# Attention loop of a two-layer local transformer: merged rotary products, a swapped sum, fewer reciprocals, a new order of the loop

## The diff under test

- The cosine and the sine product of q (and of k) become one VectorE operation over a tile with both halves, `qk_cs`. The halves of a head are no longer exchanged as VectorE reads them for the sine product; GpSimd's sum reads the sine product with the halves exchanged, and the tables are laid out for that.
- One reciprocal takes four heads' row sums instead of two.
- The order of the operations inside `step` is another one on each engine; the heads are masked and exponentiated in another order; the output projection and the addition of its rows come with a lag of four steps instead of three, so that there is one more draining step.
- In step 0 TensorE projects v ahead of turning k. In layer 1 the input of block 0 is turned and copied out earlier in the previous feed-forward, and the last part of that feed-forward's W2 product comes behind the projections of k and q; ScalarE and VectorE have the matching parts (`next_hi`, `next_lo`).

```diff
 # GpSimd
                 def add_up(b, which):
...
-                    pool.tensor_tensor(qk_cos[:, which], qk_cos[:, which], qk_sin[:, which], ALU.add).then_inc(z_ready[which], 1)
+                    z, other = (qk_cs[:, a, which].rearrange("p (h a d) -> p h a d", a=2, d=DH // 2) for a in range(2))
+                    pool.tensor_tensor(z, z, other[:, :, ::-1, :], ALU.add).then_inc(z_ready[which], 1)
 # TensorE
                 def step(n, i):
-                    if live(n, 1):
-                        turn_qk(n - 1, 0)
                     if live(n, 0):
                         transposes(n)
-                    if live(n, 3):
-                        project_out(n - 3)
+                    if live(n, 4):
+                        project_out(n - 4)
                     if live(n, 0):
                         project(n, 1, qk_raw[1])
...
                         turn_probs(n - 2, 3)
+                        values(n - 2, 0)
                         values(n - 2, 1)
-                        values(n - 2, 0)
                         values(n - 2, 2)
                         values(n - 2, 3)
                     if live(n, 1):
                         scores(n - 1, 1)
                     if live(n, 0):
-                        turn_qk(n, 1)
-                        project(n, 2, v_raw)
+                        if type(n) is int and n == 0:
+                            if lay:
+                                down(lay * NG - 1, FC - 1)
+                            pe.wait_ge(ffn_split, FIRST + SPLITS * lay)
+                            project(n, 2, v_raw)
+                            turn_qk(n, 1)
+                        else:
+                            turn_qk(n, 1)
+                            project(n, 2, v_raw)
+                        turn_qk(n, 0)
 
                 if lay:
+                    pe.wait_ge(act_ready, FC * (lay * NG - 1) + FC - 2)
+                    transposes(0, ahead=True)
                     down(lay * NG - 1, FC - 2)
-                    pe.wait_ge(act_ready, FC * (lay * NG - 1) + FC - 1)
-                    transposes(0, ahead=True)
-                    down(lay * NG - 1, FC - 1)
                     pe.wait_ge(act_ready, FC * lay * NG)
...
-                for n in range(NB, NB + 3):
+                for n in range(NB, NB + 4):
                     step(n, n % 2)
 # VectorE
-                def cosines(b, which):
-                def sines(b, which):
+                def rotations(b, which):
...
+                    dve.tensor_tensor(qk_cs[:, :, which].rearrange("p a (h d) -> p a h d", d=DH),
+                                      bank[:, which].rearrange("p (h d) -> p h d", d=DH)[:, None, :, :].broadcast_to([P, 2, HEADS, DH]),
+                                      rope[:, b % BPB, :, which][:, :, None, :].broadcast_to([P, 2, HEADS, DH]), ALU.mult).then_inc(rotated[which], 1)
...
-                    dve.reciprocal(pinv[:, 2 * p:2 * p + 2], psums[:, 2 * p:2 * p + 2]).then_inc(inverted, 1)
+                    dve.reciprocal(pinv[:, 2 * p:2 * p + 4], psums[:, 2 * p:2 * p + 4]).then_inc(inverted, 1)
...
                 def step(n, i):
+                    if live(n, 3):
+                        weigh(n - 3, 6)
+                    if live(n, 1):
+                        sums(n - 1, 1)
+                        rotations(n - 1, 1)
+                    if live(n, 2):
+                        hide(n - 2, 3, i)
+                        hide(n - 2, 0, i)
+                        hide(n - 2, 2, i)
+                        hide(n - 2, 1, i)
+                    if live(n, 1):
+                        rotations(n - 1, 0)
+                        normalise_k(n - 1)
+                        sums(n - 1, 0)
                     if live(n, 2):
                         hide(n - 2, 5, i)
+                        hide(n - 2, 7, i)
                         hide(n - 2, 4, i)
+                        hide(n - 2, 6, i)
                         inverses(n - 2, 0)
                     if live(n, 1):
+                        if type(n) is int and n == 1 and lay:
+                            add_up(lay * NG - 1, NG - 1)
                         k_lo(n - 1, 1 - i)
                     if live(n, 0):
                         lo(n)
                     if live(n, 2):
+                        weigh(n - 2, 2)
                         weigh(n - 2, 0)
                     if live(n, 1):
                         q_lo(n - 1)
+                    if live(n, 4):
+                        add_rows(n - 4)
                     if live(n, 2):
-                        inverses(n - 2, 1)
-                        inverses(n - 2, 3)
-                    if live(n, 3):
-                        add_rows(n - 3)
-                    if live(n, 2):
-                        weigh(n - 2, 2)
                         inverses(n - 2, 2)
-                        weigh(n - 2, 6)
...
                 step(NB, 0)
                 step(NB + 1, 1)
+                step(NB + 2, 0)
                 dve.wait_ge(hs_moved, moved_in(lay) + 48 * GB)
                 settle(dve)
                 norm_stats(n0, 0)
...
                 first_apply()
                 w1_rest(0)
-                step(NB + 2, 0)
+                step(NB + 3, 1)
                 w1_rest(1)
```

More of the change, by code:

```diff
@@ L261, in build @@
         waited = sem("waited")
-        HIDDEN = (1, 2, 3, 0, 6, 7, 5, 4)
-        EXPED = (1, 3, 0, 2, 6, 7, 5, 4)
-        INVERTED = (0, 1, 3, 2)
+        HIDDEN = (3, 0, 2, 1, 5, 7, 4, 6)
+        EXPED = (3, 0, 2, 1, 5, 7, 4, 6)
+        INVERTED = (0, 2)
         TURNED = (0, 1, 2, 3)
         P_OUT = (0, 1, 2, 3)
-        VALUED = (1, 0, 2, 3)
-        P_DVE = (0, 2, 6)
-        P_ACT = (1, 7, 5)
+        VALUED = (0, 1, 2, 3)
+        P_DVE = (2, 0, 6)
+        P_ACT = (1, 5, 7)
         P_POOL = (3, 4)
@@ L321, in build @@
         l_stat_step = sem("l_stat_step")
-        l_eps = sem("l_eps")
+        eps_step = sem("eps_step")
         l_rs = sem("l_rs")
@@ L451, in build @@
         f_step = sem("f_step")
-        f_eps = sem("f_eps")
         f_rs = sem("f_rs")
@@ L683, in _ @@
                 some = slice(g * GB, (g + 1) * GB)
-                inverse_root(l_mv[:, some, 1], l_rstd[:, some], 1e-5, l_stats, (g + 1) * GB, l_eps, g + 1, l_rs, GB)
+                inverse_root(l_mv[:, some, 1], l_rstd[:, some], 1e-5, l_stats, (g + 1) * GB, eps_step, g + 1, l_rs, GB)
             pool.iota(iota1[:], pattern=[[1, P]], base=1, channel_multiplier=0,
@@ L870, in next_mask @@
                 def next_mask(b):
-                    pool.wait_ge(masked, nth(HIDDEN, k0 + b, 4))
+                    pool.wait_ge(masked, nth(HIDDEN, k0 + b, 6))
                     settle(pool)
@@ L876, in step @@
                 def step(n, i):
+                    if live(n, 4):
+                        weigh(n - 4, 3)
+                        weigh(n - 4, 4)
+                    if live(n, 2):
+                        root(n - 2, 1, 2)
+                        add_up(n - 2, 1)
+                        add_up(n - 2, 0)
                     if live(n, 0):
                         stage_h(n)
+                    if live(n, 2):
+                        root(n - 2, 0, i)
                     if i == 0 and live(n, 4) and live(n, 2):
                         next_mask(n - 4)
-                    if live(n, 2):
-                        root(n - 2, 0, i)
-                    if live(n, 3):
-                        weigh(n - 3, 3)
-                        weigh(n - 3, 4)
-                    if live(n, 1):
-                        root(n - 1, 1, 2)
-                        add_up(n - 1, 1)
-                        add_up(n - 1, 0)
                 pool.tensor_copy(mask_even[:, 1], mask_tab[:, 0]).then_inc(mask_set, 1)
@@ L1177, in _, with hi @@
                 k0 = lay * NB
-                def hi(b):
-                    if not lay and type(b) is int and b == 0:
+                def hi(b, ahead=False):
+                    if not ahead and type(b) is int and b == 0:
                         return
@@ L1329, in values_out, with begin @@
                     act.activation(oT[:], bank[:, 7].rearrange("p (c t) -> p c t", t=P), ACT.Copy).then_inc(ot_ready, 1)
+                def begin():
+                    if lay:
+                        act.activation(warm[:], warm[:], ACT.Exp).then_inc(gate_exp, 1)
+                        act.wait_ge(w2_used, FC * NG * lay)
+                    clear()
                 def step(n, i):
+                    if live(n, 3):
+                        probs_out(n - 3, 3)
                     if live(n, 2):
-                        exponent(n - 2, 6)
+                        exponent(n - 2, 3)
+                        exponent(n - 2, 0)
+                        exponent(n - 2, 2)
+                        v_out(n - 2, i)
+                        exponent(n - 2, 1)
+                        exponent(n - 2, 5)
                     if live(n, 1):
+                        if type(n) is int and n == 1:
+                            begin()
```

(115 more changed lines are left out.)

125 lines of the change are left out of this document (33 added, 92 removed).

## What the kernel has to compute

```python
# DIM 256, HEADS 8, DIM_HEAD 64, WINDOW 128; x is (2, 2048, 256), 32 blocks of 128 rows in all
def _layer(x, wqkv, qs, ksc, wo, lg, lb, w1, b1, w2, b2):
    h = shift_token(x)
    q, k, v = jnp.split(h @ wqkv, 3, axis=-1)          # then split into heads
    q = l2norm(q) * qs
    k = l2norm(k) * ksc
    q, k = rotary_xpos(q, k)                           # q*cos*scale + rotate_half(q)*sin*scale, k with /scale
    o = local_attention(q, k, v)                       # softmax over this and the previous window
    x = x + o @ wo
    h = shift_token(x)
    h = (h - h.mean(-1, keepdims=True)) / jnp.sqrt(h.var(-1, keepdims=True) + 1e-05) * lg + lb
    a, g = jnp.split(h @ w1 + b1, 2, axis=-1)
    return x + (a * gelu(g)) @ w2 + b2
def rotate_half(x):
    x1, x2 = jnp.split(x, 2, axis=-1)
    return jnp.concatenate([-x2, x1], axis=-1)
```

## Baseline

| | before |
|---|---|
| time, median of 3 runs | 1545.92 us (1544.76 to 1546.83) |
| the profiled execution: its own time, its span | 1545.06 us, 1543.3 us |
| mean granted TensorE clock | 0.978 of full |
| TensorE busy | 1444.5 us (94% of the span) |
| VectorE busy | 1154.8 us (75%) |
| ScalarE busy | 1032.7 us (67%) |
| GpSimd busy | 791.2 us (51%) |
| chain that ended last, by engine | PE 78%, DVE 9%, ACT 5%, issue 4%, POOL 2%, DMA 1% |

### One profiled run, no edit

One profiled execution on the slowest core, in us unless ns is written; L12 is line 12 of the kernel. 1 busy time (PEld: TensorE's weight loads), 2 busy tenths in 40 slices (PEclk: granted clock), 3 DMA queues, 4 the chain that ended last, 5 costly groups with the idle time before them and its releaser, 6 DMA issues.

```text
span 1543.3 us, 35609 instructions
## 1 busy us (share of the span) xinstructions
PE 1444.5 (94%) x10243; PEld 1198.0 (78%) x10243; DVE 1154.8 (75%) x3321; ACT 1032.7 (67%) x2612; POOL 791.2 (51%) x971
## 2 busy tenths in 40 slices
PE   7899994899999999979999979999999999799996
PEld 6458883788888888858888858888888887687775
DVE  6763686888888888875666478888888887656664
ACT  5222575788888888864554468888888888355453
POOL 4003365666666666643323556666666664334442
PEclk9999997999999999999999999999999999899998
DMA  5001334100000000002000020000000000011211
GB/s 182 1 1 36 117 96 111 59 7 5 5 5 5 5 5 5 5 8 98 14 21 16 19 66 7 6 5 5 5 5 5 5 5 8 32 37 33 63 32 60
DMA packets 59312, 46.60 MB, mean 30 GB/s; under 512 B 13662, under 2 KB 56002, under 8 KB 59234
## 3 DMA queue, kind: packets, MB, share of 16 engines
q1 hardware_dynamic: 59234, 45.65, 10.0%
HBM read 26.24 MB, written 8.39 MB: 22 GB/s over the span
## 4 chain that ended last, share of the span: by engine, by line
PE 78%; DVE 9%; ACT 5%; issue 4%; POOL 2%; DMA 1%; DVEq 0%; ACTq 0%; SPq 0%; POOLq 0%
PE bank L2013 8%; PE bank L1981 8%; PE bank L1927 7%; PE bank L1940 7%; PE bank L1846 6%; PE bank L1848 6%; PE bank L1847 6%; PE bank L1874 4%; PE bank L2084 3%; PE bank L2085 3%; PE bank L2086 3%; PE bank L1695 2%; DVE act_full L2787 2%; PE bank L1771 2%; PE bank L1772 1%
## 5 line engine op out<-in xcount | busy, mean ns | idle before, releaser
L1283 ACT ACTIVATE prob<-prob,neg_max 128x256 f32<-128x256 f32 x512 | 258.3, 508 | 9.2 <-DVE neg_max L2598 6.3
L845 POOL TENSOR_TENSOR rnorm<-sumsq,neg_half 128x8 f32<-128x8 f32 x128 | 212.9, 1663 | 24.5 <-POOL sumsq L842 24.5
L859 POOL TENSOR_TENSOR qk_cos<-qk_cos,qk_sin 128x512 f32<-128x512 f32 x128 | 181.2, 1417 | 60.8 <-DVE qk_cos L2462 44.8
L1846 PE MATMUL bank<-wqkv_hi,hT_hi 128*128 128x512 f32 x384 | 174.4, 454 | 17.1 <-DVE hT_lo L2448 17.1
L2084 PE MATMUL bank<-h_hi,w_hi 128*128 128x512 f32 (+1 forms) x352 | 141.4, 402 | 16.7 <-POOL h_lo L906 16.7
L1848 PE MATMUL bank<-wqkv_hi,hT_lo 128*128 128x512 f32 x384 | 153.3, 399 | 0.0
L1426 ACT ACTIVATE act_hi<-act_full 128x512 fp32r<-128x512 f32 x96 | 60.7, 632 | 137.8 <-DVE act_full L2787 137.8
L1847 PE MATMUL bank<-wqkv_lo,hT_hi 128*128 128x512 f32 x384 | 152.2, 396 | 0.0
L1981 PE MATMUL bank<-ident,prob 128*128 128x128 f32 x1024 | 147.1, 276 | 3.1 <-DVE prob L2637 2.1
L2787 DVE SCALAR_TENSOR_TENSOR act_full<-bank,b_sb,gelu_sb 128x512 f32<-128x512 f32 x96 | 71.8, 747 | 94.8 <-ACT gelu_sb L1422 58.6
L1981 PEld LDWEIGHTS bank<-ident,prob 128*128 128x128 f32 x1024 | 117.7, 140 | 30.7 <-DVE prob L2637 3.4
(11 more groups left out here) (283 smaller groups left out, 4117.8 us busy)
## 6 DMA issues: line engine op xcount, KB each, us to landing
x_sb<-in_L_attn_hidden_states SPq DMA_DIRECT2D x8, 512.0 KB, 7.6
x_in<-in_L_attn_hidden_states SPq DMA_DIRECT2D x8, 512.0 KB, 4.9
x_scratch<-x_in SPq DMA_DIRECT2D x8, 512.0 KB, 3.1
f_x<-x_scratch SPq DMA_DIRECT2D x8, 512.0 KB, 4.6
out<-f_y SPq DMA_DIRECT2D x8, 512.0 KB, 3.2
raw<-in_L_ffn_w SPq DMA_DIRECT2D x6, 640.0 KB
hs<-x_sb SPq DMA_DIRECT2D x16, 224.0 KB
hs<-x_sb SPq DMA_DIRECT2D x64, 56.0 KB
```

Source lines behind the costliest of these rows:

```text
L845: pool.tensor_tensor(rnorm[:, part * HEADS:(part + 1) * HEADS], sumsq[:, which * HEADS:(which + 1) * HEADS], neg_half[:, 0:HEADS], ALU.pow ...
L859: pool.tensor_tensor(qk_cos[:, which], qk_cos[:, which], qk_sin[:, which], ALU.add).then_inc(z_ready[which], 1)
L1283: act.activation(prob[:, h], prob[:, h], ACT.Exp, bias=neg_max[:, h:h + 1], scale=-1.0, accum_out=psums[:, h:h + 1]).then_inc(exped, 1)
L1846: pe.matmul(bank[:, to], hT_hi[:, c], wqkv_hi[:, c, cols], start=(c == 0), stop=False)
```

## Timing with the edit

Change in run time: +0.51%.

The changed kernel takes 1553.96 us (median of 5 runs, 1551.96 to 1555.2) against 1545.92 us before: 8.0 us more, ratio 1.0051 with a 95% interval of 1.004 to 1.0062. The change costs time, although VectorE has less to do.

What follows compares the result with a forecast made beforehand. TensorE was taken to set the loop's pace, with 51.00 us of work in a 51 us stretch. 12 us lost at the attention's ends less 9 us gained at its starts, about 3 us up: 1548.5 us, range 1539 to 1557.

Steps and rivals of the forecast that it cites:

- The main cause: End of attention: the statistics follow block 30's late addition, starting 6 us later; 12 us lost in two layers.
- The loop keeps its step: Attention loop: TensorE sets the pace, its matmuls stay the same, merged operations only widen VectorE's slack; no time change.
- The feared rival: Every loop step: longer GpSimd sum, k late at TensorE, 0.12 us over some 60 steps, 1556 us; slower overall 0.40.
- The gain at the beginnings: Start of each layer's attention: v's projection moved and the fourth step's output projection gone; together 9 us gained.
- The missing output projection in the fourth step: Head of each layer: the output projection comes a step later, so the fourth step lacks one; some 1.6 us per layer.
- The projection of v moved into the wait for k: Step 0: v's projection fills TensorE's 5.09 us wait; 2 us gained in layer 0, an estimated 4 us in layer 1.
- the low clock: Head of layer 0: it hits the next projection instead of v's, so 2 us is counted, not 2.7 us.
- The drain: Last steps of each layer's attention: only the late projection's delay was counted, 12 us in two layers.

## Looking back

### Why the prediction was right in direction and range, and where its sum was off

The forecast was 1548.5 us, between 1539 and 1557, with slower as the likeliest of three; measured were 1553.96 us. It summed 12 us lost at the ends of the attention and 9 us gained at its beginnings. (12 less 9 from 1545.92 us gives 1548.9 and not 1548.5.) Such a sum is a rise of 0.2%, so that the side was called by a chance of 0.40 for slower more than by the sum.

- **The main cause, predicted and shown.** The output projection and the addition of its rows to x come one step later than before. VectorE works strictly in order, and block 30's addition stands ahead of the statistics for the feed-forward's layer norm, which need only blocks 0 to 3. So VectorE idles 6.19 us for TensorE, and the first W1 matmul comes 17.84 us after the last value products instead of 12.10, in each layer: 11.5 us in two (12 were forecast). With the statistics put ahead of that addition, and all else of the change left in, the kernel took 1541.1 us, 12.4 us less as each is compared with its own runs of before (8.0 + 4.4). With only this order put into the kernel before (its last addition ahead of the statistics), it took 1559.58 us, 14.1 us more. The Trainium skill, "PSUM — Partial Sum Buffer", section "Engine vs sequencer instructions", says that VectorE's queue is strictly first in, first out; the trace agrees: VectorE waited 6.19 us in front of the late addition, and the statistics behind it, which took no wait at all where they stood first, did not pass it.
- **The loop keeps its step: right.** TensorE was full at 12.74 us a step before and after. The operations saved VectorE 1.5 us in 51 us, which nobody waited for. The feared rival, that GpSimd's sum with swapped halves would run longer, did not come: 1419 ns against 1417.
- **The gain at the beginnings was sized at 9 us; 5.9 us came, and the drains, the last steps of each layer's attention, took back 1.7.** This is the step that failed, and mostly in one term. *The missing output projection in the fourth step* was counted at 1.6 us a layer, its whole length. In layer 0, from the turning of that step's input to its first projection, it was 1.31 us instead of 1.77, a gain of 0.46, because the projection had filled a wait: without it TensorE waits 0.93 us for the input's low half. From the turning of block 2's input to that of block 7's, when the loop is steady, the two layers gained only 0.31 and 0.10 us. *The projection of v moved into the wait for k* was counted at 2 us in layer 0 and, with the last W2 part, at 4 us in layer 1, and that was nearly right: up to the turning of block 2's input the layers gained 1.70 and 3.76 us. As foretold, the low clock then fell on the next projection (granted clock 0.50 from 274.1 to 276.7 us in layer 0). *The drain* had no cost in the sum apart from the late projection, but up to the end of the last value products it lost 0.25 us in layer 0 and 1.42 us in layer 1, some 1.3 us of the latter by a lower clock. So 4.2 us of the 9 were left, and 11.5 less 4.2 is 7.3 us in the two traces, against 8.0 us in the medians.
- **What stays open.** How much of the gain is v's place alone: with v put back behind k in the changed kernel, the steady loop of layer 0 was reached 3.30 us later and that of layer 1 2.79 us later, in one run, with the low clock on other matmuls than in either kernel. The 0.25 us that the drain lost in layer 0 were not tried by themselves.

### What to carry to other kernels

When a stage of a software pipeline is given one step more of lag, look at what each in-order engine has behind that stage after the last step: work of the next phase that needs nothing of it will queue behind it, and a wait there has no loop to hide in. The cure costs little: let the independent work go first, and put the late addition into the next wait (here it went into GpSimd's inverse roots, where it made the way from the statistics to the normalisation 0.6 us longer, and the kernel came out 4.4 us faster than before instead of 8.0 us slower). And price work that is moved out of a step by what TensorE does in its place, a wait that it had covered, and not by its length.

### What the runs showed of the hardware

TensorE's clock fell in one execution where, in another of the same order on TensorE, it stayed up. Timelines of TensorE in the drain of layer 1, first the changed kernel, then the one with the statistics first:

```profile
1309.95 1.96 PE L1978 MATMUL bank<-ident,prob 128*128 128x128 f32 x8 [0.69 <-ACT prob L1287]
1311.84 1.90 PE L2010 MATMUL bank<-pT,v_sb 128*64 128x128 f32 x16
```

```profile
1300.84 0.63 PE L1978 MATMUL bank<-ident,prob 128*128 128x128 f32 x4 [0.69 <-ACT prob L1287]
1301.68 0.66 PE L1978 MATMUL bank<-ident,prob 128*128 128x128 f32 x4 [0.21 <-ACT pT L1311]
1302.27 1.09 PE L2010 MATMUL bank<-pT,v_sb 128*64 128x128 f32 x16
```

Behind equal waits (1.16 and 0.69 us) the sixteen value products took 1.90 us in the first, at a granted clock near 0.5 from 1310.0 to 1313.5 us, and 1.09 us in the second, at full clock; from the first turning of block 31's probabilities to the end of its value products it was 6.43 against 5.17 us, while in layer 0 the changed kernel itself took 5.17 us. The two kernels differ only in what VectorE does behind the last weighting of each layer's attention, so 1.3 us of a single trace can be the clock's chance alone. The Trainium skill, "TensorE: Matmul & The Clock Gate", Part 1, says that one kernel has different numbers of matmuls at the low clock in different runs, depending on the state at its start. Here it is two executions of two kernels, in the middle of the run, that differ so.

Merging two VectorE products into one of twice the elements saved 153 ns: 1217 ns for 1024 elements a partition against 684 and 686 ns for 512 each. A reciprocal of four columns took 171 ns against 159 ns for two.
